# A first estimate from residue 7's input, and 16 steps of the recurrence in place of 17

**Profiler page.** One profiled execution on the slowest core, in us unless ns is written; L12 is line 12 of the kernel. 1 busy time (PEld: TensorE's weight loads), 2 busy tenths in 40 slices (PEclk: granted clock), 3 DMA queues, 4 the chain that ended last, 5 costly groups with the idle time before them and its releaser, 6 DMA issues.

```text
span 365.6 us, 9532 instructions
## 1 busy us (share of the span) xinstructions
PE 331.4 (91%) x4054; PEld 220.9 (60%) x4054; DVE 226.5 (62%) x464; ACT 190.2 (52%) x415; POOL 71.7 (20%) x78
## 2 busy tenths in 40 slices
PE   7979998999998999898888989799999999998990
PEld 2445656566545889655566369347748645763890
DVE  5689768689858513336946773753447384345893
ACT  2998688888868400044762646550247343033560
POOL 4027778876540001000000000000002000000000
PEclk9999999999999999899999999999999999999997
DMA  9970000000043000020000000000000000000004
GB/s 256 110 200 4 2 4 2 2 4 4 3 101 73 4 4 4 4 61 2 0 2 2 0 3 0 3 0 2 2 0 2 0 3 0 2 2 1 2 0 117
DMA packets 7570, 8.95 MB, mean 24 GB/s; under 512 B 3856, under 2 KB 6816, under 8 KB 7200
## 3 DMA queue, kind: packets, MB, share of 16 engines
q1 hardware_dynamic: 5862, 7.28, 9.3%
q10 hardware_dynamic: 1664, 1.05, 1.0%
HBM read 5.70 MB, written 1.05 MB: 18 GB/s over the span
## 4 chain that ended last, share of the span: by engine, by line
PE 62%; DVE 17%; ACT 13%; issue 5%; ACTq 1%; DVEq 0%
PE bank L701 27%; PE bank L1136 6%; PE bank L284 6%; PE bank L278 5%; PE bank L1063 4%; PE bank L1074 4%; PE bank L902 2%; ACT lnv L383 2%; PE bank L926 2%; ACT rs L388 2%; DVE arena L1846 1%; DVE xn L370 1%; PE bank L815 1%; ACT arena L1317 1%; PE bank L1000 1%
## 5 line engine op out<-in xcount | busy, mean ns | idle before, releaser
L377 ACT ACTIVATE sq<-bank 128x512 f32<-128x512 f32 x33 | 19.5, 593 | 59.7 <-PE bank L278 49.7
L701 PE MATMUL bank<-xn,sb_w_attn 128*128 128x512 f32 x64 | 34.5, 621 | 3.0 <-DVE attn_scratch L1607 1.8
L383 ACT ACTIVATE lnv<-bank 128x512 f32<-128x512 f32 x33 | 19.7, 597 | 30.2 <-PE bank L284 30.1
L284 PE MATMUL bank<-sq,sb_consts 128*128 128x512 f32 x66 | 34.8, 611 | 0.6 <-ACT sq L377 0.3
L629 POOL COPY arena<-arena 64x512 f32<-64x512 f32 (+1 forms) x32 | 32.9, 1104 | 5.4 <-ACT arena L1318 4.5
L701 PE MATMUL bank<-sb_consts 128*128 128x512 f32 (+2 forms) x80 | 31.5, 504 | 0.0
L1136 PEld LDWEIGHTS bank<-arena,sb_w_late 128*128 128x128 f32 x180 | 23.0, 190 | 10.8 <-DVE arena L1904 8.0
L1136 PE MATMUL bank<-arena,sb_w_late 128*128 128x128 f32 (+1 forms) x180 | 26.4, 283 | 1.4 <-DVE arena L1904 0.3
L701 PE MATMUL bank<-arena 64*32 64x256 f32 (+4 forms) x450 | 25.6, 388 | 2.1 <-ACT arena L1318 1.3
L621 POOL TENSOR_TENSOR attn_scratch<-attn_scratch 128x512 f32<-128x512 f32 x16 | 20.4, 1276 | 33.0 <-DVE attn_scratch L1617 33.0
L1074 PE MATMUL bank<-arena,sb_w_late 128*128 128x128 f32 x136 | 26.3, 276 | 0.0
(11 more groups left out here) (213 smaller groups left out, 658.1 us busy)
## 6 DMA issues: line engine op xcount, KB each, us to landing
sb_w_late<-in_w_late SPq DMA_DIRECT2D x1, 1100.5 KB, 17.2
arena<-in_w_spec SPq DMA_DIRECT2D x4, 256.0 KB
arena<-arena SPq DMA_DIRECT2D x4, 256.0 KB, 5.1
arena<-fourier SPq DMA_DIRECT2D x1, 768.0 KB, 15.0
sb_w_attn<-in_w_attn SPq DMA_DIRECT2D x1, 641.0 KB, 5.4
xR<-in_x ACTq DMA_DIRECT2D x4, 128.0 KB, 3.2
xR<-in_x SPq DMA_DIRECT2D x4, 128.0 KB, 3.8
arena<-arena SPq DMA_DIRECT2D x4, 128.0 KB, 2.4
```

The costliest lines, as they stand in the source:

```text
L284: pe.matmul(bank[:, var_bank(i), :], mean32, sq[:, i % 2, :], start=True, stop=True)\
L377: act.activation(sq[:, i % 2, :], bank[:, centre_bank(i), :], ACT.Square).then_inc(S("ln_squared"), 1)
L383: act.activation(lnv[:, i % 2, :], bank[:, var_bank(i), :], ACT.Ln, bias=LN_EPS[norm_of(i)])\
L701: return mm(ps, lhsT, rhs, start=True, stop=True)
```

**Starting point.**

| what | value |
|---|---|
| time, median of 3 runs | 369.08 us (366.45 to 369.7) |
| the profiled execution: its time, its span | 367.5 us, 365.6 us |
| granted TensorE clock, mean | 0.989 |
| TensorE matmul busy, share of the span | 331.4 us, 91% |
| VectorE, ScalarE busy | 226.5 us (62%), 190.2 us (52%) |
| steps of the first recurrence (first input matmul to last sigmoid's end) | 214.90 to 230.84 us |
| steps of the second recurrence | 340.40 to 356.33 us |
| ScalarE's sigmoid table ready, first recurrence | 214.77 us |

**Task.**

```python
def _L1_ffn_ref(x, W, V, gamma, beta):
    BN_EPS = 1e-05
    B, T, H = (x.shape[0], x.shape[1], W.shape[0])
    Wx = jnp.einsum('bti,hi->bth', x, W)
    flat = Wx.reshape(B * T, H)
    mean = jnp.mean(flat, axis=0)
    var = jnp.var(flat, axis=0)
    Wx = ((flat - mean) * jax.lax.rsqrt(var + BN_EPS) * gamma + beta).reshape(B, T, H)
    Vt = V.T
    def step(yt, wx_t):
        yt = jax.nn.sigmoid(wx_t + yt @ Vt)
        return (yt, yt)
    y0 = jnp.zeros((B, H), dtype=Wx.dtype)
    _, ys = jax.lax.scan(step, y0, jnp.swapaxes(Wx, 0, 1))
    return jnp.swapaxes(ys, 0, 1)
...
    t = t + _L1_ffn_ref(_ln_t(t), L1_ffn_W, L1_ffn_V, L1_ffn_gamma, L1_ffn_beta)
...
    t = t + _L3_ffn_ref(_ln_t(t), L3_ffn_W, L3_ffn_V, L3_ffn_gamma, L3_ffn_beta)
```

**Modification.** There are 16 steps and not 17. Ahead of them ScalarE computes residue 7's estimate as sigmoid(z + half of V's row sums), which is what a step from 0.5 gives; the row sums are two one-column matmuls in the triangle stage and one VectorE operation that halves them. VectorE normalises residue 7 first, interleaved with residue 0, and TensorE waits for both residues' halves. GpSimd's two memsets to 0.5 in each recurrence are gone. The residue kept and compared is 7, not 0, and the stores are cut accordingly: residues 0 to 6, then 7.

```diff
--- before.py
+++ after.py
@@ -51,8 +51,7 @@
 RES = 8
 PASS = T // RES
 HALF = G // 2
-STEPS = 17
-LAST_RES = (STEPS - 1) % RES
+STEPS = 2 * RES
 HT = T // 2
 FREQ = HT
 LAGS = T // 4
@@ -215,6 +214,7 @@
         wz = c_["wz"].rearrange("p (j o) -> p j o", j=8)
         wz_rows, b2 = c_["wz_rows"][0:CT, :], c_["b2"][0:CT, :]
         bz2 = sb("bz2", [P, 1])
+        v_half = sb("v_half", [P, 2])
         rwt, rvt, rgam, rbet, band = ([c_[f"{n}{i}"] for i in range(2)]
                                       for n in ("rwt", "rvt", "rgam", "rbet", "band"))
         band = [b.rearrange("p (k n) -> p k n", k=3) for b in band]
@@ -533,11 +533,11 @@
                              .rearrange("(r k) g c -> r g k c", k=RES)[:, :, ks],
                              xN[C * q:C * q + C, :, ks, :]).then_inc(S(done), 16)
 
-        FIRST_OUT, LAST_OUT = slice(LAST_RES + 1, RES), slice(0, LAST_RES + 1)
+        FIRST_OUT, LAST_OUT = slice(0, RES - 1), slice(RES - 1, RES)
 
         def store_first(engine, qs):
 
-            engine.wait_ge(S("x_early"), 2 * RES - LAST_RES - 1)
+            engine.wait_ge(S("x_early"), 2 * RES - 1)
             for q in qs:
                 store(engine, q, FIRST_OUT, "stored")
 
@@ -667,7 +667,6 @@
             pool.wait_ge(S("x_tri"), CH)
             def guess(i):
                 for h in range(2):
-                    link(pool.memset(y_[:, h, RES - 1, 1:PASS + 1, :], 0.5))
                     link(pool.memset(y_[:, h, RES - 1, 0:1, :], 0.0))
                 pool.sem_inc(S("y_guess"), 1)
 
@@ -1007,6 +1006,8 @@
                 last = pe.transpose(bank[:, 4 + m // 4, (m % 4) * P:(m % 4 + 1) * P], z_cols[:, m * P:(m + 1) * P], ident)
                 if m % 4 == 3:
                     last.then_inc(S("z_ps"), 1)
+            for i in range(2):
+                full(bank[:, 6, 1 + i:2 + i], rvt[i], ones)
             full(bank[:, 6, 0:1], wz_rows, b2).then_inc(S("bz_ps"), 1)
             keep_busy(BUSY_TRI[2], 7)
             pe.wait_ge(S("bz2"), 1)
@@ -1064,18 +1065,17 @@
 
                 pe.wait_ge(S("bn_rstd"), i + 1)
                 pe.wait_ge(S("y_guess"), i + 1)
-                pe.wait_ge(S("z_in"), RES * i + 1)
+                pe.wait_ge(S("z_in"), RES * i + 2)
                 for h in range(2):
                     drive(0, h)
                 for s_ in range(STEPS):
                     for h in range(2):
-                        if s_ > 0:
-                            pe.wait_ge(S(f"step_y{i}{h}"), s_)
+                        pe.wait_ge(S(f"step_y{i}{h}"), s_ + 1)
                         mm(place(s_, h), rvt[i], before(h, s_ % RES), start=False, stop=True)\
                             .then_inc(S(f"step_ps{i}{h}"), 1)
                         if s_ + 1 < STEPS:
                             if s_ + 1 < RES:
-                                pe.wait_ge(S("z_in"), RES * i + s_ + 2)
+                                pe.wait_ge(S("z_in"), RES * i + min(s_ + 3, RES))
                             drive(s_ + 1, h)
                 pe.wait_ge(S("settled_rows"), i + 1)
                 full(bank[0:1, 0, 0:1], moved[:, 1:2], ones[:, 0:1]).then_inc(S("settled_sum"), 1)
@@ -1448,6 +1448,10 @@
                 link(act.activation(rst[:, 5:6], bank[:, 5, 0:1], ACT.Ln, bias=LN_TOK))
                 act.activation(rst[:, 6:7], rst[:, 5:6], ACT.Exp, scale=-0.5).then_inc(S("bn_rstd"), 1)
                 sigmoids()
+                for h in range(2):
+                    act.wait_ge(S("guess_in"), 2 * i + h + 1)
+                    act.activation(y_[:, h, RES - 1, 1:PASS + 1, :], z_[:, h, RES - 1, :, :], ACT.Sigmoid,
+                                   bias=v_half[:, i:i + 1]).then_inc(S(f"step_y{i}{h}"), 1)
 
                 for s_ in range(STEPS):
                     if s_ == STEPS - 1:
@@ -1769,6 +1773,7 @@
                 dve.tensor_tensor(of_rows(flat(zc, k)), by_row(bank[:, 4 + k, :]), spread_rows(zst[:, 0, :], k), ALU.add)\
                     .then_inc(S("z_c"), 1)
             dve.wait_ge(S("bz_ps"), 1)
+            dve.tensor_scalar(v_half[:, :], bank[:, 6, 1:3], 0.5, None, ALU.mult)
             dve.tensor_tensor(bz2[:, :], bank[:, 6, 0:1], bz, ALU.add).then_inc(S("bz2"), 1)
             for k in range(2):
                 dve.wait_ge(S("z_sq"), k + 1)
@@ -1826,16 +1831,24 @@
                 link(dve.scalar_tensor_tensor(out=rst[:, 9:10], in0=rst[:, 7:8], scalar=rst[:, 0:1], in1=rbet[i],
                                               op0=ALU.mult, op1=ALU.subtract))
 
-                for r in range(RES):
-                    for h in range(2):
-                        if i == 0:
-                            wx_r = bank[:, r // 4:CH:2, :].rearrange("p k (g n w) -> p n k g w", g=G, w=4)[:, :, :, HALF * h:HALF * h + HALF, r % 4]
-                            z_r = z_[:, h, r, :, :].rearrange("p (n k) g -> p n k g", k=2)
-                        else:
-                            wx_r = bank[:, 0:CH, :].rearrange("p k (g n r) -> p k n g r", g=G, r=RES)[:, :, :, HALF * h:HALF * h + HALF, r]
-                            z_r = z_[:, h, r, :, :].rearrange("p (k n) g -> p k n g", k=CH)
-                        last = dve.tensor_scalar(z_r, wx_r, rst[:, 7:8], rst[:, 9:10], ALU.mult, ALU.subtract)
-                    last.then_inc(S("z_in"), 1)
+                def normal(r, h):
+                    if i == 0:
+                        wx_r = bank[:, r // 4:CH:2, :].rearrange("p k (g n w) -> p n k g w", g=G, w=4)[:, :, :, HALF * h:HALF * h + HALF, r % 4]
+                        z_r = z_[:, h, r, :, :].rearrange("p (n k) g -> p n k g", k=2)
+                    else:
+                        wx_r = bank[:, 0:CH, :].rearrange("p k (g n r) -> p k n g r", g=G, r=RES)[:, :, :, HALF * h:HALF * h + HALF, r]
+                        z_r = z_[:, h, r, :, :].rearrange("p (k n) g -> p k n g", k=CH)
+                    return dve.tensor_scalar(z_r, wx_r, rst[:, 7:8], rst[:, 9:10], ALU.mult, ALU.subtract)
+
+                for r, h in ((RES - 1, 0), (0, 0), (RES - 1, 1), (0, 1)):
+                    if r:
+                        normal(r, h).then_inc(S("guess_in"), 1)
+                    else:
+                        last = normal(r, h)
+                last.then_inc(S("z_in"), 2)
+                for r in range(1, RES - 1):
+                    normal(r, 0)
+                    normal(r, 1).then_inc(S("z_in"), 1)
 
                 if i == 1:
                     for g in range(G):
@@ -1856,7 +1869,7 @@
 
                 for s_ in range(STEPS - RES - 1, STEPS):
                     for h in range(2):
-                        dve.wait_ge(S(f"step_y{i}{h}"), s_ + 1)
+                        dve.wait_ge(S(f"step_y{i}{h}"), s_ + 2)
                     if s_ == STEPS - RES - 1:
                         dve.tensor_copy(y_old[:, :, :, :], y_[:, :, s_ % RES, 1:PASS + 1, :]).then_inc(S("y_saved"), 1)
                         dve.wait_ge(S("y_saved"), i + 1)
```

**After the run.** Change in run time: +0.63%.

| | kernel before | changed kernel |
|---|---|---|
| time, median of 22 runs | 368.45 us (364.42 to 369.79) | 370.77 us (367.95 to 375.54) |
| ratio to before | | 1.0063, 95% interval 1.0041 to 1.0086 |
| the profiled execution: time, span | 367.5 us, 365.6 us | 371.05 us, 366.8 us |
| its time less its span | 1.9 us | 4.25 us |
| first recurrence, from ScalarE's logarithm (L1448) to the comparison's start | 213.07 to 230.96, 17.89 us | 214.49 to 232.12, 17.63 us |

The change made the kernel 2.3 us slower. The two profiled executions differ by 3.55 us in time but by 1.2 us in span, so most of the loss can't be in any row of the timeline.

What follows compares the result with a forecast made beforehand. The prediction took TensorE to bound the recurrences' steps, with VectorE setting the second's end. It summed -0.36, 0.0 and +0.1 us to about -0.3 of 369.08, predicting 368.7 us, range 366.4 to 370.2.

Steps and rivals of the forecast that it cites:

- the sum: Whole kernel: -0.36 us in the first recurrence plus 0.1 in the triangle stage, about -0.3 us of 369.08.
- First recurrence: First recurrence, whose end counts in full: -0.89 us plus 0.53 us, together -0.36 us.
- the step: First recurrence: one TensorE-bound step of two halves is taken out, -0.89 us.
- the wait for four normalisations: First recurrence's start: the first input matmul waits for the fourth normalisation, not the second, until 215.43, 0.53 us later.
- The estimate's two sigmoids: First recurrence's start: the estimate's sigmoids, 0.28 us each, run during the wait for normalisations.
- Second recurrence: Second recurrence: VectorE sets the end, with normalisations, transposes and additions as many as before; 0.0 us.
- Triangle stage: Triangle stage: two one-column matmuls and one tiny VectorE operation add perhaps 0.1 us.
- The fallback of 256 single steps: A recurrence whose residue 7 misses the threshold: some 190 us more, about 560 us; slower by over 1% given 0.04.

Runs made afterwards that it cites:

- the kernel with 2405: The kernel before with 16 steps from 0.5, no sigmoid estimate, stores cut as in the change, threshold 2^-14: 365.48 us (2 runs), ratio 0.9932.

**Why the prediction was wrong.**

The main cause: the changed kernel loses 2.3 us behind its last instruction, because TensorE's program is six instructions shorter (2407 against 2413, never executed ones included). This is shown by adding and taking away instructions that are never executed; by what means the length acts stays open. Its time stood 3.84 to 4.49 us above its span in 22 executions, that of the kernel before 1.75 to 1.93 us in 39. With six matmuls added to TensorE's branch that is never taken, and the change otherwise whole, this fell to 1.74 to 1.82 us and the time to 368.46 us, beside 368.48 of the kernel before. With six matmuls taken from the never taken branch of the kernel before, it rose to 4.06 to 4.42 us and the time to 371.38. The traces' semaphore updates place the loss: the sequence that follows the last instruction starts 0.23 us behind it in the kernel before and 2.87 us in the changed one.

- **The step that failed: the sum.** The prediction took the changes on the chain inside the span (-0.36 + 0.1 us) and applied their sum to the whole time, 369.08 us. That puts a change of what lies outside the span at nothing, without a reason. It grew by 2.3 us, nearly nine times the 0.26 us gained inside, and turned the sign: 370.77 us against 368.7 predicted, above the range's end at 370.2. The profile held a hint that the two are different things, 367.5 us of time over 365.6 us of span; that a change could move the difference was not considered.
- **First recurrence: right mechanism, one term a little too small.** Forecast was -0.89 us for the step and +0.53 for the wait for four normalisations, together -0.36. With 16 steps from 0.5 alone the recurrence got 0.90 us shorter; with the estimate but 17 steps it got 18.53 - 17.89 = 0.64 us longer. The changed kernel shows 17.89 to 17.63 us, -0.26. The mis-sized term is the wait: 0.64 in place of 0.53. Two normalisations more, 0.32 us apart, are 0.64 us; the forecast had the 0.32 right but let TensorE start 0.04 us after the fourth one's end, and compared that with a measured start that stood 0.15 us behind the second one's end (214.75 to 214.90). After the change the gap was 0.15 us again (216.81 to 216.96). The estimate's two sigmoids took 0.36 us each where 0.28 was forecast, which cost nothing, as they ended before TensorE could start.
- **Second recurrence: right.** Forecast was 0.0 us, since VectorE's transposes and additions set the end. It went from 19.31 to 19.30 us. The margin was small: with the same late start but 17 steps VectorE waited 0.52 us for a sigmoid.
- **Triangle stage: no cost, where 0.1 us was allowed.** From the matmuls of the triangle to ScalarE's logarithm it took 213.07 - 182.93 = 30.14 us before and 214.49 - 184.36 = 30.13 us after.
- **The fallback of 256 single steps**, named as the strongest way to a slower kernel (some 560 us), did not occur: the times exclude it. The kernel was slower by a way that the prediction hadn't named.
- **What misleads in the two traces.** They show 1.43 us lost ahead of the change, in a stretch at 1.2 GHz near 151 us that lasted 6.8 us and not 3.4. The kernel before, with nothing but an unused semaphore added, had the same 6.8 us, so it isn't the change's doing. The gain inside the span is hard to see for the same reason: spans of one kernel scatter by several us, and the ratio of the changed kernel with its program's length restored, 0.9975 (0.9945 to 1.0006), doesn't exclude zero. The 0.26 us rest on the rows, not on the times.

**What to carry to other kernels.**

Compare time less span before and after a change, before looking into the rows: in the kernel before it scattered by 0.2 us where times scattered by 5, and it told at once that 2.3 us weren't in any row of the timeline. Where an unrolled program gets a few instructions shorter or longer, a fixed cost of this kind may come or go with the change, as it did here, and has nothing to do with its idea; instructions in a branch that is never taken separate the two. And a step removed from a loop is worth its length only where the loop's last step ends last: here that was 0.90 us in one recurrence and nothing in its twin, where another engine was behind.

**What the runs showed that was not expected.**

- Instructions that are never executed changed the time by 2.3 to 2.9 us (368.48 to 371.38 us with six fewer on TensorE), with the same executed instructions.
- The cost is not monotone in the length: 1.7 to 1.9 us outside the span at 2413 and 2415 TensorE instructions, 3.8 to 4.5 us at 2407, 2.3 to 2.5 us at 2405. In the kernel with 2405 the sequence behind the last instruction starts 0.23 us behind it, as at 2413.
- It also scatters more where it is large: over 0.65 us in the changed kernel, over 0.2 us in the kernel before.
- A fetch of 16 KB of instructions starts right behind the last instruction, with the loss and without it. Where there is a loss, the first semaphore update comes 1.50 to 1.56 us after the fetch's end. Which engine waits there, and for what, stays open.
